# Moving a 128x4 product from GpSimd to VectorE in the second attention

### Which function is being tuned?

```python
x = x + attention_0(layernorm(x), ctx, ctx, mask)
x = x + experts_0(layernorm(x))          # 32 experts, 4 per token
x = x + attention_1(layernorm(x), ctx, ctx)   # <- the change is here
x = x + experts_1(x)                     # 8 experts, 2 per token, SiLU gating

def layernorm(x, eps=1e-5):
    m, v = mean(x), var(x)
    return (x - m) / sqrt(v + eps)       # done as x * rs + mm, rs = (v+eps)^-0.5, mm = -m * rs
```

### What does the change do?

The product of factor and minus the mean leaves GpSimd's `scale_both` and becomes an operation of VectorE, issued after the four maxima. VectorE waits there for the semaphore of GpSimd's power. What ScalarE waits for keeps its name and count.

```diff
@@ scale_both, GpSimd
                         nc.gpsimd.tensor_tensor(small["rs"][q][:, cols], small["ve"][q][:, cols], power[:, cols], ALU.pow
                                                 ).then_inc(s["rstd_both"], 1)
-                        pool.wait_ge(s["rstd_both"], i.n + 4)
-                        nc.gpsimd.tensor_tensor(small["mm"][q][:, cols], small["rs"][q][:, cols], small["nm"][q][:, cols],
-                                                ALU.mult).then_inc(s["scaled_both"], 1)
@@ VectorE
+                    def scale_means(i, cols):
+
+                        q = 1 - i.par
+                        dve.wait_ge(s["rstd_both"], i.n + 4)
+                        nc.vector.tensor_tensor(small["mm"][q][:, cols], small["rs"][q][:, cols], small["nm"][q][:, cols],
+                                                ALU.mult).then_inc(s["scaled_both"], 1)
@@ body_with_sums, VectorE
                         if on(0):
                             for r in range(UNITS):
                                 score_unit(i, r)
+                        if on(2) or on(-2):
+                            scale_means(pv, slice(0 if on(-2) else 2, 4 if on(2) else 2))
                         if on(1):
                             dve.wait_ge(s["qk_psum"], nx.g + 1)
```

### What did one profiled run look like?

The page is one execution under the profiler, slowest core; times in us unless marked ns, Lnnn a source line. Parts: engine busy times, 40 slices in busy tenths (PEclk is TensorE's granted clock), DMA queues, the critical chain, the costliest instruction groups (busy, mean ns, idle before and its releaser), DMA issues. The chain is left out here.

```text
span 1717.7 us, 56390 instructions
## 1 busy us (share of the span) xinstructions
PE 1362.3 (79%) x19788; PEld 1049.9 (61%) x19791; DVE 1180.0 (69%) x3530; ACT 974.3 (57%) x2450; POOL 1094.7 (64%) x1338
## 2 busy tenths in 40 slices
PE   5999999639677777777367889888834999999784
PEld 3777777414467667766245666666622787777573
DVE  5788888689577777777357989998867232222175
ACT  2788888527455555555056877877826444444342
POOL 3778778400477777777576777777111777777773
PEclk8999999869899999999678999999965999999987
DMA  4311111000144444443233222222000221221184
GB/s 149 105 46 42 40 46 38 21 7 1 32 109 107 108 106 108 104 110 102 66 98 123 67 64 70 68 66 67 21 13 7 55 54 54 55 55 53 54 240 130
DMA packets 136994, 122.84 MB, mean 72 GB/s; under 512 B 27675, under 2 KB 121915, under 8 KB 136123
## 3 DMA queue, kind: packets, MB, share of 16 engines
q0 software_dynamic: 26624, 56.35, 13.0%
q1 hardware_dynamic: 110078, 64.47, 12.5%
q10 hardware_dynamic: 192, 0.67, 0.1%
HBM read 80.24 MB, written 41.18 MB: 71 GB/s over the span
## 5 line engine op out<-in xcount | busy, mean ns | idle before, releaser
L1579 POOL DMA_INDIRECT arena<-expert_rows,token_of_slot x432 | 415.6, 962 | 283.4 <-issue 220.3
L426 POOL DMA_INDIRECT arena<-slot_results,slot x256 | 253.1, 989 | 100.5 <-issue 76.0
L1970 DVE TENSOR_TENSOR arena<-bank,arena 128x352 f32<-128x352 f32 x144 | 75.4, 524 | 223.2 <-ACT arena L1949 223.2
L1903 PE MATMUL bank<-W,arena 128*128 x576 | 197.0, 465 | 0.9 <-ACT arena L1961 0.9
L1814 POOL DMA_INDIRECT token_results<-arena,slot x144 | 141.4, 982 | 53.7 <-issue 45.3
L452 POOL TENSOR_TENSOR arena<-arena,fixed 128x1024 f32<-128x1024 f32 x64 | 122.6, 1917 | 56.5 <-ACT arena L756 54.3
L1677 PE MATMUL bank<-arena 128*128 128x128 f32 x1152 | 142.6, 278 | 0.0
L1917 PEld LDWEIGHTS bank<-W,arena 128*128 128x128 f32 (+1 forms) x864 | 115.1, 191 | 38.0 <-issue 30.6
L748 ACT ACTIVATE arena<-bank 128x512 f32<-128x512 f32 x256 | 131.6, 602 | 11.5 <-PE bank L984 11.5
L1677 PEld LDWEIGHTS bank<-arena 128*128 128x128 f32 x1152 | 135.9, 194 | 0.2
L1622 PE MATMUL bank<-fixed,arena 128*128 128x128 f32 x288 | 48.1, 290 | 103.3 <-DMA arena<-expert_rows,token_of_slot 103.3
(11 more groups left out here) (231 smaller groups left out, 3446.8 us busy)
## 6 DMA issues: line engine op xcount, KB each, us to landing
slot_results<-arena SPq DMA_DIRECT2D x72, 256.0 KB, 2.4
arena<-in_ctx SPq DMA_DIRECT2D x64, 128.0 KB
expert_rows<-arena SPq DMA_DIRECT2D x64, 128.0 KB
arena<-token_results SPq DMA_DIRECT2D x32, 256.0 KB, 3.6
arena<-expert_rows,token_of_slot POOLq DMA_INDIRECT x432, 2.6
W<-in_w SPq DMA_DIRECT2D x4, 1032.0 KB, 5.4
X<-in_x SPq DMA_DIRECT2D x32, 128.0 KB, 2.2
arena<-slot_results,slot POOLq DMA_INDIRECT x256
```

What stands on the lines that cost most here:

```text
L426: nc.gpsimd.indirect_dma_start(out=gb[i.par][:, to:to + D], out_offset=None, in_=ys, in_offset=bass.IndirectOffsetOnAxis(ap=slot[:, at, k: ...
L1579: nc.gpsimd.indirect_dma_start(out=XE[n % R][:, c * ROW:(c + 1) * ROW], out_offset=None, in_=ts, in_offset=bass.IndirectOffsetOnAxis(ap=to ...
L1903: last = nc.tensor.matmul(H_[2 * r + u][:, 0:F1], XT[i.par][:, c * P:(c + 1) * P], W1a[:, bass.ds(x_e, 1), u * F1:(u + 1) * F1], start=Tru ...
```

### What were the times without the change?

| | before |
|---|---|
| time, median of 3 (us) | 1720.22 |
| lowest and highest (us) | 1719.73, 1725.3 |
| span of the profiled execution (us) | 1717.7 |
| VectorE busy, whole span | 1180.0 us (69%) |
| GpSimd busy, whole span | 1094.7 us (64%) |
| TensorE busy, whole span | 1362.3 us (79%) |
| gathers of the second attention (L426) | 256, 989 ns each |
| idle of GpSimd before them | 100.5 us, of which 76.0 by issue |

### What was expected?

The prediction took VectorE to set the pace in the second attention. It summed 1720.2 us and 6.4 us for VectorE's added operation, with near nothing for the wait and no gain from GpSimd, to about 1726 us, range 1713 to 1734.

### Faster or slower?

The edit hardly moved the run time (+0.49%).

| | before | after |
|---|---|---|
| time, median of 7 (us) | 1725.3 | 1731.93 |
| lowest and highest (us) | 1719.73, 1726.96 | 1727.12, 1736.75 |
| ratio after / before, 95% interval | | 1.0049 (1.0032 to 1.0066) |
| span of the profiled execution (us) | 1717.7 | 1729.9 |

The change makes the kernel slower by 0.49%, some 8 us; the two medians alone are 6.6 us apart. The table's before has four executions more than the one ahead of the prediction, and its median is 5.1 us higher. The profiled execution of before was one of its shortest (its span of 1717.7 us lies at the low end of its times), so that the two spans differ by 12.2 us, more than the medians do.

What follows compares the result with a forecast made beforehand.

Steps and rivals of the forecast that it cites:

- slower at the greatest chance: Sign of the whole change: slower 0.47, within 0.3% 0.34, faster 0.19.
- VectorE's new product: 128x4 operation plus semaphore wait before VectorE's weighing by the cosines: 0.2 us a body, 6.4 us over about 32 bodies.
- the new wait: VectorE waiting for GpSimd's power, 0.44 us after the maxima: counted once or a few times, near nothing per body.
- the base: Time of the kernel before the change, from which the forecast was summed: 1720.2 us.
- VectorE and not GpSimd sets the pace: Second attention: VectorE, busy 55.0 of 60 us, is the pacemaker; GpSimd, busy 47.7 us, is not.
- only one of the longer sort: VectorE's body in the second attention, read from maxima at 1010.42 to the next at 1022.23: 11.81 us.
- taking the product from GpSimd brings nothing: Between GpSimd's power and next gather 0.28 us a body go, without gain; if GpSimd set the pace, 8 us back, 1712 us.

### Why was the prediction right or wrong?

The prediction was 1726 us in a range of 1713 to 1734, slower at the greatest chance. The kernel came out slower and inside the range, with 1731.93 us, but the sum had its weight in the wrong term: it gave VectorE's new product 6.4 us, which took some 2, and the new wait nearly nothing, which took most of the 8 us. That the size came out near is in part luck, as one term stood in for the other. Of the 5.9 us between forecast and result 5.1 lie in the base, 1720.2 us in the sum and 1725.3 us with more executions.

**The main cause** is the new wait of VectorE for GpSimd's power. It closes a ring: in each body (one turn of the loop) VectorE's first add of gathered rows frees a buffer, GpSimd's next four gathers go into it, the power comes behind them, VectorE waits for the power before its weighing by the cosines, and 5.1 us later comes the next first add. With this wait alone added to the kernel before, and no work moved, the kernel took 1732.02 us, 1.0058 times before (1.0041 to 1.0075), and with the whole change 1.0049 times. With the wait in place but the power issued two gathers earlier the changed kernel took 1724.88 us, and the kernel before with the same reordering 1725.17 us. That the wait is the cause is shown so; that the hold on the buffer is the other half of the ring is read from the traces, and no run took that hold away.

**That VectorE and not GpSimd sets the pace before the change** was right. Where nothing disturbs them, its bodies take 11.82 and 11.44 us in turn (the prediction read only one of the longer sort), and they grew to 11.89 and 11.51 us when only a product was added to VectorE, with no wait for GpSimd. The traces also suggest what keeps GpSimd in step there, though it waits for nobody. Two timeline stretches of the kernel before:

```profile
1049.56 0.69 DVE L674 TENSOR_TENSOR arena<-arena 128x512 f32<-128x512 f32 x1
...
1049.80 1.27 POOL L426 DMA_INDIRECT arena<-slot_results,slot  x1 [0.30 <-issue]
...
1052.30 0.68 DVE L579 TENSOR_TENSOR arena<-arena 128x512 f32<-128x512 f32 x1
...
1052.63 1.17 POOL L426 DMA_INDIRECT arena<-slot_results,slot  x1 [0.30 <-issue]
```

Most gathers take GpSimd 0.94 us. But all 31 of the kernel before that start 0.16 to 0.39 us after one of VectorE's 128x512 additions (from 940 to 1210 us) end 1.49 to 1.51 us after that addition's start, whenever they started, and take 1.11 to 1.34 us. So part of GpSimd's busy time was VectorE's additions holding it back, 0.17 to 0.40 us at a time, and it had more time to spare than its busy share says. **That taking the product from GpSimd brings nothing** was right as well: from the power's end to the next gather it took 0.19 us in place of 0.43 us, so 0.24 us a body were freed, and GpSimd used them to wait, 38.6 us in all for the adds, where it had waited 7.2 us.

**That the product costs VectorE 0.2 us a body, 6.4 us in all,** was mis-sized. With the product alone the kernel took 1724.35 us against 1723.09 us, ratio 1.0003 (0.9983 to 1.0023), and two undisturbed bodies grew by 0.14 us, 0.07 us each: 2 us over some 30 bodies. The 0.16 us that the profile gives for such an operation overlap with the next one, and its start-to-start distance is what counts: in the kernel before, the two small operations on the moments start 0.08 us apart. The Trainium skill, "VectorE: DVE Perf Modes", in the section "The TRN2 errata — SBUF-src ops pay a fixed extra latency per instruction", has a table row of 58 cycles plus one per element at 0.96 GHz for an operation between tiles of SBUF; for 4 elements that is an estimate of 0.065 us, near the 0.07 us by which a body grew. The same section says that this row under-predicts the duration of a single operation, and the 0.16 us of the profile bear that out.

**That the wait costs once or a few times, and near nothing per body, as VectorE drops behind GpSimd,** is the step that failed. It took GpSimd for an engine that runs free. But GpSimd may only be two buffers ahead, and its gathers start when VectorE's add has emptied one: at the earliest 0.77 us after the add's end, and 1.12 us after it in the kernel before, so that GpSimd had 0.35 us to give. When VectorE drops behind by more, the gathers start later too, and the power again comes too late. What had to be compared was the length of the closed ring, 11.73 us with the wait alone, with the bodies of 11.44 and 11.82 us. It is longer than the first by 0.3 us. With the wait alone the shorter body takes 11.73 us, and the longer 11.89 us, where the power is done 0.34 us ahead of the maxima's end. Two undisturbed bodies take 23.62 us with the wait alone and 23.75 us with the whole change, against 23.26 us. Of 0.25 us a body the wait has 0.18 and the product 0.07, some 5 and 2 us over 30 bodies. For the whole change that fits the measured 0.49%. For the wait alone it falls short: its interval begins at 7 us, so that some 2 us or more of its time stay unexplained.

**Longer bodies.** The profiled executions of the two kernels differ by 12.2 us, and what the undisturbed bodies leave goes with longer ones. Among those that end between 950 and 1210 us the changed kernel has seven of 12.6 to 12.8 us and two of 13.8 us, the profiled execution of before none and two of 12.9 us. One of the seven can be read from these windows of the changed kernel: busy us (instructions) of TensorE, weight loads, VectorE, ScalarE and GpSimd, then granted clock, DMA share and GB/s. The granted clock of TensorE was 0.51, its 1.2 GHz level, from 1097.5 to 1100.9 us; in the 3 us ahead of that TensorE had been busy for 1.84 us:

```profile
1094.50:1097.50 3.00, 1.84 (x21) 1.62 (x29) 2.65 (x9) 3.00 (x9) 1.97 (x2) 0.98 0.17 44
1097.50:1100.90 3.40, 3.40 (x96) 2.40 (x98) 2.67 (x17) 3.21 (x10) 2.49 (x4) 0.51 0.33 94
1100.90:1104.00 3.10, 3.10 (x38) 2.09 (x30) 2.50 (x7) 1.09 (x4) 2.58 (x4) 1.00 0.24 66
```

The timeline of the same stretch shows what it costs, 31 matmuls in 2.00 us (32 in 1.12 us at the 2.4 GHz level, at 1110.01) and a weighing that waits for TensorE's projection though the power is there at 1102.36:

```profile
1097.34 2.00 PE L947 MATMUL bank<-arena 32*64 32x256 f32 x31
...
1101.32 1.04 POOL L444 TENSOR_TENSOR arena<-arena,power 128x4 f32<-128x4 f32 x1
...
1103.14 1.66 DVE L667 SCALAR_TENSOR_TENSOR arena<-bank,fixed 128x256 f32<-128x256 f32 x4 [0.58 <-PE bank L1036]
...
1110.01 1.12 PE L947 MATMUL bank<-arena 32*64 32x256 f32 x32
```

This turn of the ring took 12.67 us in place of 11.76 us. That TensorE's clock falls because the ring makes it idle is argued, and no run isolates it: the kernel with the product alone and the two with the early power show such stretches as well (granted clock of 0.96 to 0.97 from 950 to 1215 us, against 0.94 in the changed kernel, 0.95 with the wait alone and 1.00 in the profiled execution of before). A lower clock in itself is not the main cause. The changed kernel with the early power has six bodies of 12.6 to 12.8 us from 950 to 1210 us, as against seven. Over the whole program it has a mean clock of 0.917 in its ten executions, the changed kernel 0.921 in its seven, and the one with the lower clock is 7 us faster.

### What carries over to other kernels?

Before an engine is given a wait on another, follow the edge that is added around its loop: if a hold on a buffer leads back, add up the ring and compare it with the body, the shorter one too where bodies differ, for a ring that is longer than a body costs every time round, and lag doesn't pay it off. An order of two engines that merely happens to fit (here a power that ended 0.16 to 0.55 us after VectorE's weighing had begun, which nobody minded) becomes a cost once it is a dependency; putting the producer ahead of work that nobody waits for, two gathers here, takes the cost away. The Trainium skill, "Perfetto Trace Analysis", section "Optimization Strategy", says that one gap repeating on the engine that should be saturated can mean that there isn't enough SBUF or PSUM for the next tile. Here the gap that repeats is GpSimd's, which waits 27 times for a free buffer and is not the engine that sets the pace. The Trainium skill, "Perfetto Trace Analysis", section "Optimizing GPSIMD Operations", prefers other engines where possible. Here the move off GpSimd cost 0.49%, most of it through its wait. A third buffer for the gathered rows, which should open the ring too, wasn't tried.

### What did the runs show of the hardware that was not expected?

A small operation in the middle of VectorE's sequence cost 0.07 us a body though the profile gives it 0.15 us. GpSimd's issuing of an indirect gather, 0.94 us by itself, took 1.11 to 1.34 us when it began 0.16 to 0.39 us into a 128x512 f32 addition on VectorE, and ended 1.49 to 1.51 us after that addition's start in all 31 cases; the addition kept its 0.68 to 0.69 us. And executions of one and the same kernel spread by more than this change: the 25 of before went from 1716.57 to 1733.74 us, the fastest with a mean granted clock of 0.930, the slowest with 0.919. One profile each would have made the kernel with the product alone look 0.25 us a body slower than before (12.00 against 11.75 us by the mean of 23 bodies); the undisturbed bodies and the repeated times put it at 0.07 us a body and within the noise.
